# Neighbour sum of a graph network kernel on plain float32 operands instead of split float32r ones

**Profile.** How to read it: one execution, slowest core, us unless ns; L and a number is a source line. 1 busy time by engine, 2 the same in 40 slices (tenths; PEclk the granted TensorE clock), 3 DMA queues, 4 the chain that set the end, 5 groups by cost and what they waited for, 6 DMA issues and landing times.

```text
span 388.7 us, 6537 instructions
## 1 busy us (share of the span) xinstructions
PE 375.1 (97%) x2240; PEld 316.3 (81%) x2240; DVE 316.8 (82%) x630; ACT 192.7 (50%) x335; POOL 180.7 (46%) x264
## 2 busy tenths in 40 slices
PE   7889999999999999999999999999999999999992
PEld 5667888989888888888888788898888888888891
DVE  4798888978889798788979878897988979888756
ACT  4665536445453645536364553645455374453532
POOL 4874363525527363453726436352552735344221
PEclk9999999999999999999999999999999999999997
DMA  7541040030403104040220404013040300300000
GB/s 234 233 137 29 3 139 24 30 133 1 162 0 115 47 0 162 0 162 0 78 83 0 162 0 137 25 40 121 0 162 0 127 35 4 133 0 27 3 29 28
DMA packets 8222, 27.25 MB, mean 70 GB/s; under 512 B 1041, under 2 KB 1681, under 8 KB 6161
## 3 DMA queue, kind: packets, MB, share of 16 engines
q1 hardware_dynamic: 8208, 27.08, 20.3%
HBM read 22.88 MB, written 4.19 MB: 70 GB/s over the span
## 4 chain that ended last, share of the span: by engine, by line
PE 89%; DVE 5%; ACT 1%; POOL 1%; issue 1%; DMA 1%; SPq 0%; POOLq 0%; DVEq 0%
PE ps_conv L349 9%; PE ps_gate L349 9%; PE ps_gate L350 9%; PE ps_gate L351 9%; PE ps_acc L349 9%; PE ps_conv L350 8%; PE ps_conv L351 8%; PE ps_acc L350 7%; PE ps_acc L351 7%; PE ps_dist L398 7%; PE ps_gate L377 2%; PE ps_gate L489 2%; PE ps_dist L387 1%; PE ps_gate L379 1%; DMA w_all<-in_conv 1%
## 5 line engine op out<-in xcount | busy, mean ns | idle before, releaser
L994 POOL TENSOR_TENSOR att_lo<-att,att_hi 128x512 fp32r<-128x512 f32 x48 | 66.2, 1392 | 130.0 <-ACT att_hi L599 130.0
L349 PE MATMUL ps_conv<-h_hi,w_hi 128*128 128x256 f32 x288 | 84.5, 293 | 1.1 <-DVE w_lo L888 1.1
L350 PE MATMUL ps_conv<-h_lo,w_hi 128*128 128x256 f32 x288 | 81.2, 282 | 0.0
L351 PE MATMUL ps_conv<-h_hi,w_lo 128*128 128x256 f32 x288 | 81.0, 281 | 0.0
L771 DVE TENSOR_TENSOR att<-kern,maskT 128x512 f32<-128x512 f32 x64 | 45.8, 718 | 18.3 <-ACT kern L592 17.4
L349 PEld LDWEIGHTS ps_conv<-h_hi,w_hi 128*128 128x128 f32 x288 | 54.4, 189 | 5.7 <-issue 5.7
L592 ACT ACTIVATE kern<-ps_dist 128x512 f32<-128x512 f32 x64 | 38.1, 596 | 40.1 <-PE ps_dist L398 40.0
L599 ACT ACTIVATE att_hi<-att 128x512 fp32r<-128x512 f32 x64 | 40.1, 628 | 29.9 <-DVE att L771 29.9
L350 PEld LDWEIGHTS ps_conv<-h_lo,w_hi 128*128 128x128 f32 x288 | 54.5, 189 | 0.0
L351 PEld LDWEIGHTS ps_conv<-h_hi,w_lo 128*128 128x128 f32 x288 | 54.5, 189 | 0.0
L349 PE MATMUL ps_acc<-h_hi,w_hi 128*128 128x258 f32 x128 | 40.8, 318 | 0.4 <-issue 0.4
(11 more groups left out here) (156 smaller groups left out, 954.5 us busy)
## 6 DMA issues: line engine op xcount, KB each, us to landing
maskT<-in_maskT SPq DMA_DIRECT2D x16, 1024.0 KB, 5.1
xT_new<-in_xT SPq DMA_DIRECT2D x16, 256.0 KB, 2.6
out_dram<-o_nat SPq DMA_DIRECT2D x15, 256.0 KB, 2.2
w_all<-in_conv SPq DMA_DIRECT2D x1, 576.0 KB, 5.7
w_all<-in_gate SPq DMA_DIRECT2D x1, 576.0 KB, 8.8
w_all<-in_conv SPq DMA_DIRECT2D x2, 256.0 KB, 3.5
out_dram<-o_nat SPq DMA_DIRECT2D x2, 128.0 KB, 1.7
wm<-in_msg SPq DMA_DIRECT2D x1, 66.0 KB, 2.5
```

What stands on the lines that cost most here:

```text
L349: nc.tensor.matmul(dst, lhs_hi, rhs_hi, start=start, stop=False)
L350: nc.tensor.matmul(dst, lhs_hi, rhs_lo, start=False, stop=False)
L351: return nc.tensor.matmul(dst, lhs_lo, rhs_hi, start=False, stop=stop)
L994: nc.gpsimd.tensor_tensor(att_lo[:, c, :], att[:, c, :], att_hi[:, c, :].bitcast(F32), ALU.subtract).then_inc(att_lo_made[c], 1)
```

**Old kernel.**

| | us |
|---|---|
| median of 3 runs | 390.99 (390.26 to 391.08) |
| profiled execution's own span | 388.7 |
| TensorE matmul (PE) busy | 375.1 (97%) |
| VectorE (DVE) busy | 316.8 (82%) |
| ScalarE (ACT) busy | 192.7 (50%) |
| GpSimd (POOL) busy | 180.7 (46%) |

**Task.**

```
h = relu(bn1(conv1(x)));  x_conv = relu(bn2(conv2(h)) + x)     # conv2: 17 taps
s = x @ w_se.T + b_se                                         # 3 coordinates
dist = |s_n|^2 + |s_m|^2 - 2 s_n.s_m
A = exp(-dist) * mask                                         # "att", 512 x 512
msg = relu(x @ w_msg.T + b_msg)                               # 512 x 128
x_nmp = A @ msg                                               # the neighbour sum
# GRU of (x_conv, x_nmp) as input and x as state, then layernorm(x + GRU)
```

**Modification.** The high and low buffers of messages (`msg_hi`, `msg_lo`) and attention (`att_hi`, `att_lo`) go, and with them the eight float32r roundings and subtractions of the attention and the subtraction of the messages in each batch. The relu of the messages writes one plain float32 buffer, `msg`, and the neighbour sum is four matmuls a batch of `msg` and `att` as they are, in float32. The waits follow: TensorE waits for `att_made` and `msg_made`, and the mask of the next batch, which overwrites `att`, waits for the end of the neighbour sum (`nmp_done`).

```diff
--- before.py
+++ after.py
@@ -109,8 +109,7 @@
         h1 = sb("h1", [P, 3, HALF])
         h1_hi = sb("h1_hi", [P, 2, 3, PHASE], F32R)
         h1_lo = sb("h1_lo", [P, 2, 3, PHASE], F32R)
-        msg_hi = sb("msg_hi", [P, 2, NCH, D], F32R)
-        msg_lo = sb("msg_lo", [P, 2, NCH, D], F32R)
+        msg = sb("msg", [P, 2, NCH, D])
         msg_part = sb("msg_part", [P, NCH, MC])
         msg_sum = sb("msg_sum", [P, NCH, MC])
         coord_sq = sb("coord_sq", [P, NCH, SE])
@@ -121,8 +120,6 @@
         dist_rhs = sb("dist_rhs", [NK, N], F32R)
         kern = sb("kern", [P, NCH, N])
         att = sb("att", [P, NCH, N])
-        att_hi = sb("att_hi", [P, NCH, N], F32R)
-        att_lo = sb("att_lo", [P, NCH, N], F32R)
         even_part = sb("even_part", [P, HALF])
         odd_part = sb("odd_part", [P, HALF])
         odd_neg = sb("odd_neg", [P, HALF])
@@ -425,11 +419,11 @@
 
             def neighbours(b, k):
                 for c in range(NCH):
-                    pe.wait_ge(att_lo_made[c], done(b))
+                    pe.wait_ge(att_made[c], done(b))
                     if c == 0:
-                        pe.wait_ge(msg_lo_made, done(b))
-                    last = split_matmul(ps_acc[:, :], msg_hi[:, k, c, :], msg_lo[:, k, c, :],
-                                        att_hi[:, c, :], att_lo[:, c, :], c == 0, c == NCH - 1)
+                        pe.wait_ge(msg_made, done(b))
+                    last = nc.tensor.matmul(ps_acc[:, :], msg[:, k, c, :], att[:, c, :],
+                                            start=c == 0, stop=c == NCH - 1)
                 last.then_inc(nmp_done, 1)
 
             def gates(b, k, first):
@@ -568,11 +562,11 @@
                 nc.scalar.activation(h1[:, 0:2, :].rearrange("p h u -> p (h u)"), ps_gate[:, Z, :], ACT.Relu,
                                      bias=shift_bn[:, 0:1], scale=scale_bn[:, 0:1]).then_inc(h1_taken, 1)
 
-            def hi_msg(j, k, again):
+            def relu_msg(j, k, again):
                 act.wait_ge(msg_sum_made, done(j))
                 if again:
                     act.wait_ge(nmp_done, done(j - 2))
-                nc.scalar.activation(msg_hi[:, k, :, :], msg_sum[:, :, 0:D], ACT.Relu).then_inc(msg_hi_made, 1)
+                nc.scalar.activation(msg[:, k, :, :], msg_sum[:, :, 0:D], ACT.Relu).then_inc(msg_made, 1)
 
             def lhs(j, again):
@@ -591,12 +585,6 @@
                     act.wait_ge(att_made[c], done(b - 1))
                 nc.scalar.activation(kern[:, c, :], ps_dist[:, 1 - c % 2, :], ACT.Exp, scale=-1.0
                                      ).then_inc(kern_made[c], 1)
-
-            def hi_att(b, c, first):
-                act.wait_ge(att_made[c], done(b))
-                if not first:
-                    act.wait_ge(nmp_done, done(b - 1))
-                nc.scalar.activation(att_hi[:, c, :], att[:, c, :], ACT.Copy).then_inc(att_hi_made[c], 1)
 
             def branches(b, first):
                 act.wait_ge(conv_sum_made, done(b))
@@ -678,22 +666,18 @@
                     act.wait_ge(wsum_made, 2)
                     hi_weights(6)
                 kernel_exp(b, 1, first)
-                hi_att(b, 0, first)
                 if not last:
                     shift_x(b + 1, nk, not first)
-                hi_att(b, 1, first)
                 kernel_exp(b, 2, first)
                 if first:
                     take_h1(b + 1, True)
                 kernel_exp(b, 3, first)
-                hi_att(b, 2, first)
-                hi_att(b, 3, first)
                 if first:
                     act.wait_ge(wgate_loaded, 16)
                     for g in (7, 8, 9):
                         hi_weights(g)
                 if not last:
-                    hi_msg(b + 1, nk, not first)
+                    relu_msg(b + 1, nk, not first)
                 branches(b, first)
 
             over_batches(act, step, (16, 32))
@@ -730,7 +714,7 @@
                     msg_bias[:, :].rearrange("p (c m) -> p c m", c=1).to_broadcast([P, NCH, MC]), ALU.add
                 ).then_inc(msg_part_made, 1)
                 if again:
-                    dve.wait_ge(msg_lo_made, done(j - 1))
+                    dve.wait_ge(msg_made, done(j - 1))
                     dve.wait_ge(rows_made, done(j - 1))
                 dve.wait_ge(msg_part_made, done(j))
                 nc.vector.tensor_tensor(msg_sum[:, :, :], ps_gate[:, :, 0:MC], msg_part[:, :, :], ALU.add
@@ -744,12 +728,6 @@
                     msg_sum[:, :, D:D + SE].rearrange("p c (r s) -> p c r s", r=1).to_broadcast([P, NCH, 2, SE])
                 ).then_inc(coord_hi_made, 1)
 
-            def lo_msg(j, k):
-                dve.wait_ge(msg_hi_made, done(j))
-                nc.vector.scalar_tensor_tensor(
-                    out=msg_lo[:, k, :, :], in0=msg_sum[:, :, 0:D], scalar=0.0,
-                    in1=msg_hi[:, k, :, :].bitcast(F32), op0=ALU.max, op1=ALU.subtract).then_inc(msg_lo_made, 1)
-
             def rhs(j, again):
                 dve.wait_ge(rows_turned, done(j))
                 if again:
@@ -767,7 +745,7 @@
                     dve.wait_ge(mask_loaded[k], landed(half))
                 dve.wait_ge(kern_made[c], done(b))
                 if not first:
-                    dve.wait_ge(att_lo_made[c], done(b - 1))
+                    dve.wait_ge(nmp_done, done(b - 1))
                 nc.vector.tensor_tensor(att[:, c, :], kern[:, c, :], maskT[:, k, c, :], ALU.mult
                                         ).then_inc(att_made[c], 1)
 
@@ -782,13 +760,6 @@
                 nc.vector.scalar_tensor_tensor(out=odd_part[:, :], in0=ps_acc[:, 1:HALF + 1],
                                                scalar=scale_bn[:, 1:2], in1=x_shift[:, k, HALF:N],
                                                op0=ALU.mult, op1=ALU.subtract).then_inc(odd_part_made, 1)
-
-            def lo_last_att(b):
-
-                dve.wait_ge(att_hi_made[NCH - 1], done(b))
-                nc.vector.tensor_tensor(att_lo[:, NCH - 1, :], att[:, NCH - 1, :],
-                                        att_hi[:, NCH - 1, :].bitcast(F32), ALU.subtract
-                                        ).then_inc(att_lo_made[NCH - 1], 1)
 
             def conv_branch(b, first):
                 dve.wait_ge(odd_part_made, done(b))
@@ -919,7 +890,6 @@
             take_msg(0, False)
             lo_weights(3)
             lo_weights(4)
-            lo_msg(0, 0)
 
             def step(b, half, k, first, last):
                 nk = 1 - k
@@ -949,7 +919,6 @@
                 mask(b, half, k, 3, first)
                 if not last:
                     sum_h1(b + 1)
-                lo_last_att(b)
                 if first:
                     take_msg(b + 1, True)
                     lo_weights(7)
@@ -958,7 +927,6 @@
                     normalise(b - 1, not (isinstance(b, int) and b == 1))
                 lo_branches(b, nk, first, last)
                 if not last:
-                    lo_msg(b + 1, nk)
                     keep_x(b + 1, half + k, nk, not first)
 
             over_batches(dve, step, (0, 16, 32))
@@ -988,11 +956,6 @@
                 nc.gpsimd.tensor_tensor(h1_lo[:, k, :, PAD:PAD + HALF], h1[:, :, :],
                                         h1_hi[:, k, :, PAD:PAD + HALF].bitcast(F32),
                                         ALU.subtract).then_inc(h1_lo_made, 1)
-
-            def lo_att(b, c):
-                pool.wait_ge(att_hi_made[c], done(b))
-                nc.gpsimd.tensor_tensor(att_lo[:, c, :], att[:, c, :], att_hi[:, c, :].bitcast(F32), ALU.subtract
-                                        ).then_inc(att_lo_made[c], 1)
 
             def make_rows(j):
 
```

More of the change, by code:

```diff
@@ L199, in gnn_program @@
         h1_taken = sem("h1_taken")
-        msg_hi_made = sem("msg_hi_made")
+        msg_made = sem("msg_made")
         dist_lhs_made = sem("dist_lhs_made")
         kern_made = [sem(f"kern_made{c}") for c in range(NCH)]
-        att_hi_made = [sem(f"att_hi_made{c}") for c in range(NCH)]
         xc_hi_made = sem("xc_hi_made")
@@ L215, in gnn_program @@
         h1_hi_even = sem("h1_hi_even")
-        msg_lo_made = sem("msg_lo_made")
         msg_part_made = sem("msg_part_made")
@@ L239, in gnn_program @@
         rows_made = sem("rows_made")
-        att_lo_made = [sem(f"att_lo_made{c}") for c in range(NCH)]
         var4_made = sem("var4_made")
@@ L657, in _ @@
             hi_weights(4)
-            hi_msg(0, 0, False)
+            relu_msg(0, 0, False)
             def step(b, half, k, first, last):
@@ L1087, in step @@
                     lo_x(b + 1, nk)
-                for c in range(NCH - 1):
-                    lo_att(b, c)
                 if first:
```

**Forecast.** The prediction took TensorE to bound the kernel where the change acts: 390.99 us + 14.6 for plain matmuls - 0.5 for splits, with 2.4 saved and 2.6 added about cancelling, gave 405.0 us, range 401.0 to 410.0 us.

**Outcome.** The kernel now needs 2.1% more time.

The changed kernel takes 398.91 us (median; 398.4 to 399.66) against 390.66 us (390.26 to 391.08) of the kernel before on the same chip: a ratio of 1.0209, interval 1.0196 to 1.0222, or 8.25 us slower. 405.0 us was forecast, in a range from 401.0 to 410.0 us. The profiled executions span 397.3 and 388.7 us, 8.6 us apart.

What follows compares the result with a forecast made beforehand.

Steps and rivals of the forecast that it cites:

- The removed splits are off the path in the steady batches: Splits of attention and messages on ScalarE, GpSimd and VectorE: removing them takes nothing from the end in steady batches.
- A plain product costs four passes at float32r pace, 0.91 us: Neighbour sum on TensorE: 4 x 0.2275 us a plain matmul, 0.91 us more a batch, 14.6 us over 16 batches.
- 0.0125 us of start-up saved on three passes gives 2.4 us: Plain matmuls of the neighbour sum: the part not growing with columns, saved on three of four passes, 2.4 us less.
- going in and out costs 2.6 us: TensorE around the neighbour sum: changing to and from plain float32 may cost 0.08 us twice a batch, 2.6 us.
- The splits are worth 0.5 us in all: Removed splits: 0.5 us given back in all, for the first batch and 0.3 us idle ahead of the neighbour sum.
- Faster after all, if plain float32 streamed as the transposes do: Neighbour sum: four plain matmuls take 1.64 us, 1.09 us less a batch, kernel 373.5 us; chance of faster 0.06.

**Why the prediction was right in its way and wrong in its size.**

**The main cause, and the direction.** The change makes the kernel slower because four plain float32 products take longer on TensorE, the engine that sets the end, than the twelve float32r matmuls they replace: 3.43 us a batch instead of 2.73 us. A steady batch grew from 23.041 to 23.736 us, by 0.695 us, or 11.1 us over 16 batches. The prediction said slower for this reason. With the plain matmuls put in and every split kept, the kernel took 401.26 us against 390.93 us, and a steady batch 23.734 us; so the matmuls alone make the whole of the growth in the steady batches. Fewer waits at the start of the kernel take some 2.9 us off again.

**The removed splits are off the path in the steady batches.** This held. 150 us of work on VectorE, ScalarE and GpSimd went, and the steady batch is 23.73 to 23.74 us with the splits or without.

**A plain product costs four passes at float32r pace, 0.91 us.** The time fits four passes, but not at that pace. Doubling the plain matmuls gave 3.434 us more for four products, 0.8585 us each, issued as two matmuls 0.429 us apart. This is 0.05 us less a product, or 3.3 us over 64. The granted clock in this stretch is 1.00, the level of 2.4 GHz. Float32r matmuls of 512 and of 256 columns start 0.2275 and 0.12 us apart, so a column takes 0.42 ns and each has 0.0125 us beside its columns; 2 x 512 columns at 0.42 ns are 0.43 us, so a matmul of a plain product has next to nothing beside them. The Trainium skill, page "FP8 and Floating Point Precision", section "TensorE Precision Notes", states four passes for true FP32; by that rule, the trace agrees, with two matmuls a product and each as long as two streams of 512 columns. Sixteen float32r matmuls in place of the four products took 0.303 us a batch more than the products: counted as four passes, a pass takes 0.215 us in the plain form and 0.2275 to 0.2325 us as a float32r matmul of its own.

**0.0125 us of start-up saved on three passes gives 2.4 us, and going in and out costs 2.6 us; the two cancel.** This is the step that failed. The saving was seen and a little small (2.4 us against 3.3 us). The cost that was to cancel it did not come. Four products at the price found inside a doubled row of them, less the 2.73 us of the float32r ones, give 0.704 us; the change as a whole costs 0.695 us a batch, so going into and out of plain float32 costs nothing that shows, where 0.16 us a batch was put. The 0.08 us had been read behind the float32 transposes, where two taps start 0.20 us apart instead of 0.12 us. Behind a distance matmul of the kernel before, all of whose operands are float32r, the taps do the same:

```profile
158.50 0.50 PE L398 MATMUL ps_dist<-dist_rhs,dist_lhs 16*128 16x512 f32 x1
158.92 0.39 PE L349 MATMUL ps_conv<-h_hi,w_hi 128*128 128x256 f32 x1
159.15 0.28 PE L350 MATMUL ps_conv<-h_lo,w_hi 128*128 128x256 f32 x1
```

They start 0.23 us apart, so such a delay need not come from a change of type. What makes it was not tried.

**The splits are worth 0.5 us in all.** This step failed too, and by nearly as much: some 2.9 us of waiting goes. With the splits gone and twelve float32r matmuls a batch (on other operands), the kernel took 388.95 us against 390.93, 2.0 us less, although those matmuls ran 0.07 us a batch slower, 1.1 us in all. Its first batch took 2.38 us less, and the stretch ahead of its first transposes 0.4 us less. In the first batch of the kernel before, TensorE waits 1.28 us for a split of gate weights that VectorE makes once, behind the split of the last attention chunk in its order; 0.26 us for the attention's low part; and 0.18 us for the conv branch. With what the matmuls behind them lose, these are 2.5 us, and all three waits are gone after; the longer neighbour sum alone covers some 0.8 us of them, as the kernel with plain matmuls and all splits kept shows. The prediction looked only at the wait that named a split of the attention (0.3 us), not at what stood behind those splits in the order of VectorE and GpSimd.

**The sum, mended.** 16 x 0.695 = 11.1 us, less about 2.5 us in the first batch and 0.4 us ahead of it, is 8.2 us; 8.25 us was timed. (The two profiled spans are 8.6 us apart, as the changed kernel's profiled execution came 0.46 us later to its first waits.) The forecast was 14.1 us more (14.6 less 0.5), so 5.9 us too much. Some 3.5 us of this are the matmuls (14.6 forecast, 11.1 measured): 2.6 us for going in and out that were not paid, and 0.9 us of saving that was put too small. The other 2.4 us are waits at the start of the kernel (0.5 forecast, 2.9 measured).

**Faster after all, if plain float32 streamed as the transposes do.** This was the prediction's strongest way to a faster kernel. Four transposes of 128 columns took 0.41 us, so 512 columns would be 0.41 us and the kernel 373.5 us. A product takes 0.8585 us, more than twice that. The trace has one matmul for each transpose and two for each plain product; per matmul and column the two are close (0.41 and 0.429 us for 512 columns).

**What to carry to other kernels.**

Where TensorE sets the end, count its passes over the columns first: work taken from other engines bought nothing in a steady loop that does not wait for them, 150 us of it here. A split of three float32r matmuls is cheaper than a plain float32 product (0.68 us against 0.86 us for 512 columns here), and plain float32 in turn is cheaper than four float32r matmuls. Read the first pass of a loop and what stands ahead of it by themselves, and there follow the order of each engine behind the removed instruction: the wait that goes may carry another instruction's name. And before a delay is put down to a change of type, look whether it also stands where the type does not change.

**What was not expected of the hardware.**

- A plain float32 matmul of 512 columns runs as two matmuls 0.429 us apart with next to no fixed part; cut into two of 256 columns it costs 0.003 us more for each further matmul of the trace. The float32r taps of 256 columns start 0.12 us apart, those of 512 columns 0.2275 us.
- Float32r matmuls of one shape have two paces: 0.2275 us in the neighbour sum that reads attention and messages, and 0.2325 us where the sum's matmuls read x and weights instead (sixteen a batch against twelve; the gates' 27 matmuls of the same shape take 6.30 us, 0.2333 us each). The 0.07 us a batch by which the kernel with twelve such matmuls exceeds the one before is 12 x 0.005 us. What makes the difference was not tried and stays open.
